# Attention scores in two rounded-fp32 parts on two row halves of TensorE, with value products in blocks of two key tiles

**Trace summary.** One profiled execution on the slowest core, in us unless ns is written; L12 is line 12 of the kernel. 1 busy time (PEld: TensorE's weight loads), 2 busy tenths in 40 slices (PEclk: granted clock), 3 DMA queues, 4 the chain that ended last, 5 costly groups with the idle time before them and its releaser, 6 DMA issues. The chain is left out here.

```text
span 1819.1 us, 33645 instructions
## 1 busy us (share of the span) xinstructions
PE 1733.7 (95%) x10572; PEld 1002.7 (55%) x10572; DVE 1034.3 (57%) x1712; ACT 988.7 (54%) x1453; POOL 787.0 (43%) x850
## 2 busy tenths in 40 slices
PE   3799999999999999999999989999999999999997
PEld 2333434334333343344344337888888888888886
DVE  2778878778787788788788833232323232323232
ACT  2376777677677577667677764333333333333332
POOL 4455655555555466455456312333323232324221
PEclk9799999999999999999999999999999999999998
DMA  4344334334434423433342431001101010101010
GB/s 128 114 124 128 96 121 136 94 111 130 118 99 126 133 87 123 127 112 104 118 127 88 137 102 53 24 30 41 46 24 46 23 46 23 46 23 46 0 47 23
DMA packets 147452, 151.16 MB, mean 83 GB/s; under 512 B 22700, under 2 KB 126828, under 8 KB 147340
## 3 DMA queue, kind: packets, MB, share of 16 engines
q1 hardware_dynamic: 147340, 149.52, 26.4%
HBM read 100.17 MB, written 48.28 MB: 82 GB/s over the span
## 5 line engine op out<-in xcount | busy, mean ns | idle before, releaser
L563 DVE TENSOR_REDUCE neg_max<-mx_ps 128x1 f32<-128x512 f32 x1024 | 679.8, 689 | 198.8 <-PE mx_ps L746 193.6
L464 ACT ACTIVATE probs<-sc_ps 128x1024 f32<-128x1024 f32 x512 | 520.0, 1021 | 236.0 <-PE sc_ps L715 235.0
L955 POOL TENSOR_TENSOR ssq<-ssq,sq 128x512 f32<-128x512 f32 x120 | 168.0, 1400 | 451.6 <-ACT sq L1003 451.6
L759 PE MATMUL av_ps<-probs,vx 128*32 128x256 f32 x4096 | 329.8, 395 | 0.0
L1031 DVE TENSOR_TENSOR h<-up_ps,silu 128x512 f32<-128x512 f32 x128 | 88.5, 692 | 412.6 <-PE up_ps L1100 341.3
L746 PE MATMUL mx_ps<-gu_n 99*128 99x512 bf16 x512 | 197.3, 392 | 26.4 <-DMA gu_n<-parts_d 16.2
L746 PE MATMUL mx_ps<-qk_odd 99*128 99x512 bf16 x512 | 198.5, 393 | 21.7 <-issue 17.1
L1001 ACT ACTIVATE hh<-h 128x512 fp32r<-128x512 f32 x128 | 80.9, 632 | 254.2 <-DVE h L1031 254.2
L1100 PE MATMUL gate_ps<-yh,wgu 128*128 128x512 f32 x512 | 199.3, 389 | 1.2 <-POOL power L944 1.2
L1088 PE MATMUL out_ps<-wp,hh 128*128 128x512 f32 x512 | 200.1, 391 | 0.4 <-DVE hl L1035 0.4
L1088 PE MATMUL out_ps<-wp,hl 128*128 128x512 f32 x512 | 199.3, 389 | 0.0
(11 more groups left out here) (102 smaller groups left out, 2385.7 us busy)
## 6 DMA issues: line engine op xcount, KB each, us to landing
parts_d<-parts SPq DMA_DIRECT2D x64, 384.0 KB, 2.5
gu_n<-parts_d SPq DMA_DIRECT2D x384, 64.0 KB
qk_odd<-parts_d SPq DMA_DIRECT2D x384, 64.0 KB
xs<-in_x_dram SPq DMA_DIRECT2D x16, 512.0 KB, 3.5
wf<-in_L_ffn_w_gate_up_dram SPq DMA_DIRECT2D x32, 256.0 KB, 3.0
y_d<-y_s SPq DMA_DIRECT2D x16, 512.0 KB, 3.3
yf<-y_d SPq DMA_DIRECT2D x16, 512.0 KB, 4.3
gu_n<-in_x_dram SPq DMA_DIRECT2D x8, 1024.0 KB, 7.4
```

What stands on the lines that cost most here:

```text
L464: act.activation(probs[:, k, 2 * half:2 * half + 2, :], sc_ps[j % 2][:, :, :], ACT.Exp).then_inc(exp_done, 1)
L563: dve.tensor_reduce(out=neg_max[:, par, i:i + 1], in_=mx_ps[i % 2][:, :], axis=AX.X, op=ALU.max, negate=True).then_inc(max_done, 1)
L759: last = pe.matmul(av_ps[32 * h:32 * h + 32, cols], vx[:, par, k, GH * g + h, :], probs[:, k, h, cols], start=(a == 0), stop=(k == TT - 1) ...
L955: pool.tensor_tensor(ssq[:, par, :], ssq[:, par, :], sq[:, f % 2, :], ALU.add).then_inc(ssq_done, 1)
```

**Old kernel.**

| | before |
|---|---|
| time, median of 3 runs | 1817.53 us (1816.84 to 1819.52) |
| the profiled execution | 1820.88 us, span 1819.1 us |
| TensorE busy | 1733.7 us (95%) |
| VectorE busy | 1034.3 us (57%) |
| ScalarE busy | 988.7 us (54%) |
| GpSimd busy | 787.0 us (43%) |
| share of 16 DMA engines, q1 | 26.4% |

**Task.**

```python
Q, K, V = (proj(Wq), proj(Wk), proj(Wv))          # [b, h, t, 16], fp32
att = jnp.einsum('bhqd,bhkd->bhqk', Q, K) * (1.0 / math.sqrt(Dh))
att = att + b[0]
att = att * m + (1.0 - m) * NEG_INF               # m: mask of the keys
att = jax.nn.softmax(att, axis=-1)
y = jnp.einsum('bhqk,bhkd->bhqd', att, V)
...
x = x + ffn(y)                                    # silu(gate) * up, rms norm, projection
```

**Change tried.** Queries and keys are split into two rounded-fp32 parts instead of three bf16 parts, with three products of 16 rows, two rows of bias and two of maxima: 52 rows. Even heads lie on partitions 0 to 51 and odd heads on 64 to 115, and matmuls that follow each other alternate between the halves. The value products of two key tiles come together, with 512 columns each, in units 2 and 6 of a step; before, there were eight pieces with 256 columns. GpSimd's splits have one subtraction (maxima: a copy and a subtraction). The transfers are regrouped; `neg_max` columns are ordered by the head's parity.

```diff
-Q_PART = (0, 0, 0, 1, 1, 2)
-K_PART = (0, 1, 2, 0, 1, 0)
-NPROD = len(Q_PART)
+NPROD = 3
 ROW_BIAS = NPROD * DH
-ROW_MAX = ROW_BIAS + 3
-ROWS = ROW_MAX + 3
+ROW_MAX = ROW_BIAS + 2
+ROWS = ROW_MAX + 2
+HALF = 64
...
-        parts = sb("parts", [P, 2, 3, T], BF16)
-        qk = (gu_n, sb("qk_odd", [P, 2, NH, T], BF16))
+        parts = sb("parts", [P, 2, 2, T], F32R)
+        qk = (qk_even, sb("qk_odd", [P, 2, HP, T], F32R))
...
-                pool.tensor_tensor(rest[:, :], qk_f[:, slot, :], parts[:, slot, 0, :], ALU.subtract).then_inc(split_step, 1)
...
+                pool.tensor_tensor(parts[:, slot, 1, :], qk_f[:, slot, :], parts[:, slot, 0, :], ALU.subtract).then_inc(qk_split, 1)
...
                 def probs_times_v():
-                    a = j - AV_LAG
-                    lag = 3 if a < 0 else 2
-                    if av if a < 0 else exp:
-                        values(s - lag, (st - lag) % NG, par if st >= lag else 1 - par, a % UNITS,
-                               batch if st >= lag else batch - 1)
+                    if j not in (2, 6):
+                        return
+                    lag = 3 if j == 2 else 2
+                    if av if j == 2 else exp:
+                        for k in ((2, 3) if j == 2 else (0, 1)):
+                            values(s - lag, (st - lag) % NG, par if st >= lag else 1 - par, k,
+                                   batch if st >= lag else batch - 1)
...
-                        for h in range(2):
-                            head = GH * g + 2 * hh + h
-                            last = pe.matmul(sc_ps[j % 2][:, h, :], qk[gpar][0:ROWS, 1, head, P * k:P * k + P],
-                                             qk[gpar][0:ROWS, 0, head, :], start=True, stop=True)
+                        pair = GP * g + hh
+                        for odd in (1, 0):
+                            rows = slice(HALF * odd, HALF * odd + ROWS)
+                            last = pe.matmul(sc_ps[j % 2][:, odd, :], qk[gpar][rows, 1, pair, P * k:P * k + P],
+                                             qk[gpar][rows, 0, pair, :], start=True, stop=True)
...
             def max_bank(s, par, st, i):
-                h, q = i // TT, i % TT
+                odd, pair, q = i % 2, GP * st + i // (2 * TT), i // 2 % TT
+                rows = slice(HALF * odd, HALF * odd + ROW_MAX)
                 wait(pe, max_done, GH * TT * s + i - 1)
-                pe.matmul(mx_ps[i % 2][:, :], qk[par][0:ROW_MAX, 0, GH * st + h, P * q:P * q + P],
-                          qk[par][0:ROW_MAX, 1, GH * st + h, :], start=True, stop=True).then_inc(max_scored, 1)
+                pe.matmul(mx_ps[i % 2][:, :], qk[par][rows, 0, pair, P * q:P * q + P],
+                          qk[par][rows, 1, pair, :], start=True, stop=True).then_inc(max_scored, 1)
-            def values(group, g, par, a, batch):
-                k, half = a // 2, a % 2
+            def values(group, g, par, k, batch):
                 wait(pe, exp_done, UNITS * group + 2 * k + 2)
...
-                cols = slice(T // 2 * half, T // 2 * (half + 1))
                 for h in range(GH):
-                    last = pe.matmul(av_ps[32 * h:32 * h + 32, cols], vx[:, par, k, GH * g + h, :], probs[:, k, h, cols],
-                                     start=(a == 0), stop=(k == TT - 1), tile_position=(0, 32 * h),
+                    last = pe.matmul(av_ps[32 * h:32 * h + 32, :], vx[:, par, k, GH * g + h, :], probs[:, k, h, :],
+                                     start=(k == 0), stop=(k == TT - 1), tile_position=(0, 32 * h),
                                      skip_group_check=True)
                 last.then_inc(av_done, 1)
```

More of the change, by code:

```diff
@@ L41 @@
 ROUND_UP = 257.0 / 512.0
-Q_PART = (0, 0, 0, 1, 1, 2)
-K_PART = (0, 1, 2, 0, 1, 0)
-NPROD = len(Q_PART)
+NPROD = 3
 ROW_BIAS = NPROD * DH
-ROW_MAX = ROW_BIAS + 3
-ROWS = ROW_MAX + 3
+ROW_MAX = ROW_BIAS + 2
+ROWS = ROW_MAX + 2
+HALF = 64
+HP = NH // 2
+GP = GH // 2
+LOADS = 10
 SHIFT = 2.0 ** 20
@@ L64, in wait, with attention @@
         eng.sem_inc(passed, 1)
-def attention(nc, x, mask, wq, wk, wv, b, w_gate_up, w_proj, parts_d, bias_d, y_d, wgu_d, wp_d, gu_n, gu_in):
+def attention(nc, x, mask, wq, wk, wv, b, w_gate_up, w_proj, parts_d, bias_d, y_d, wgu_d, wp_d, gu_n, qk_even, gu_in):
     with ExitStack() as ctx:
@@ L75, in attention @@
         ident = sb("ident", [P, P])
-        w_nat = sb("w_nat", [P, 3, CT, C])
         w_h = sb("w_h", [P, 3, CT, C], F32R)
@@ L81, in attention @@
         bias_f = sb("bias_f", [NB, 2, T])
-        bias_p = sb("bias_p", [NB, 3, T], BF16)
+        bias_p = sb("bias_p", [NB, 2, T], F32R)
         xs = sb("xs", [P, CT, T])
@@ L87, in attention @@
         qk_f = sb("qk_f", [P, 2, T])
-        rest = sb("rest", [P, T])
-        parts = sb("parts", [P, 2, 3, T], BF16)
-        qk = (gu_n, sb("qk_odd", [P, 2, NH, T], BF16))
-        shift_row = sb("shift_row", [3, T], BF16)
-        zero = sb("zero", [P, 1])
+        parts = sb("parts", [P, 2, 2, T], F32R)
+        qk = (qk_even, sb("qk_odd", [P, 2, HP, T], F32R))
+        shift_row = sb("shift_row", [2, T])
         vx = sb("vx", [P, 2, TT, NH, 2 * DH])
@@ L96, in attention @@
         max_f = sb("max_f", [GH * TT, P])
-        max_r = sb("max_r", [GH * TT, 2, P])
-        max_p = sb("max_p", [GH * TT, 3, P], BF16)
+        max_p = sb("max_p", [GH * TT, 2, P], F32R)
         probs = sb("probs", [P, TT, GH, T])
+        w_nat = probs[:, 0:3, 0, :].rearrange("p i (k c) -> p i k c", k=CT)
         av_s = sb("av_s", [P, NG, T])
@@ L222, in _ @@
                 for side, row in enumerate((ROW_BIAS, ROW_MAX)):
-                    sp.dma_start(qk[par][row:row + 3, side, :, :],
-                                 shift_row[:, :].unsqueeze(1).broadcast_to([3, NH, T])).then_inc(shift_in, 16)
+                    for odd in range(2):
+                        sp.dma_start(qk[par][HALF * odd + row:HALF * odd + row + 2, side, :, :].bitcast(F32),
+                                     shift_row[:, :].unsqueeze(1).broadcast_to([2, HP, T])).then_inc(shift_in, 16)
             sp.wait_ge(x_split, CT)
@@ L231, in store_parts @@
                 wait(sp, qk_split, tile + 1, sp_passed)
-                sp.dma_start(parts_d[par, i // 2, :, P * (i % 2):P * (i % 2) + P, :].rearrange("s c t -> c s t"),
-                             parts[:, i % 2, :, :]).then_inc(parts_out[i % 2], 16)
+                for part in range(2):
+                    sp.dma_start(parts_d[par, i // 2, HP * (i % 2):HP * (i % 2) + HP, DH * part:DH * part + DH, :],
+                                 parts[:, i % 2, part, :].bitcast(F32)).then_inc(parts_out[i % 2], 16)
             def load_side(par, side, g):
[L236 to L240, removed]
+                for odd in range(2):
+                    dst = qk[par][HALF * odd:HALF * odd + ROW_BIAS, side, GP * g:GP * g + GP, :].bitcast(F32)
+                    src = parts_d[par, side].rearrange("(h o) r t -> o r h t", o=2)[odd, :, GP * g:GP * g + GP, :]
+                    both, lead = ((0, 2 * DH) if side == 0 else (DH, 0))
+                    sp.dma_start(dst[both:both + 2 * DH], src).then_inc(qkx_in[par][g], 16)
+                    sp.dma_start(dst[lead:lead + DH], src[0:DH]).then_inc(qkx_in[par][g], 16)
             def load_bias(batch, par, g):
-                sp.dma_start(qk[par][ROW_BIAS:ROW_BIAS + 3, 1, GH * g:GH * g + GH, :],
-                             bias_d[batch].unsqueeze(1).broadcast_to([3, GH, T])).then_inc(qkx_in[par][g], 16)
+                for odd in range(2):
+                    row = HALF * odd + ROW_BIAS
+                    sp.dma_start(qk[par][row:row + 2, 1, GP * g:GP * g + GP, :].bitcast(F32),
+                                 bias_d[batch].unsqueeze(1).broadcast_to([2, GP, T])).then_inc(qkx_in[par][g], 16)
             def load_qkx(batch, par, g):
@@ L258, in load_max @@
                 wait(sp, max_split, group + 1, sp_passed)
[L259 to L264, removed]
+                for odd in range(2):
+                    for i in range(2):
+                        row = HALF * odd + ROW_MAX + i
+                        sp.dma_start(qk[par][row:row + 1, 0, GP * g:GP * g + GP, :].bitcast(F32),
+                                     max_p[GP * TT * odd:GP * TT * odd + GP * TT, i, :].bitcast(F32)).then_inc(max_in, 16)
+            sp.wait_ge(bias_step, 3)
+            sp.dma_start(bias_d, bias_p[:, :, :].bitcast(F32)).then_inc(bias_stored, 16)
             sp.wait_ge(bias_stored, 16)
@@ L271, in _ @@
                 for i in range(2):
-                    sp.wait_ge(parts_out[i], 16 * side + 16)
+                    sp.wait_ge(parts_out[i], 32 * side + 32)
                 for g in range(NG):
@@ L295, in body @@
                     for i in range(2):
-                        wait(sp, parts_out[i], 32 * batch + 64, sp_passed)
+                        wait(sp, parts_out[i], 64 * batch + 128, sp_passed)
                     load_qkx(batch + 1, 1 - par, 0)
@@ L348, in split_qk @@
```

(73 more changed lines are left out.)

**Estimate beforehand.** TensorE and VectorE were taken to pace attention closely, VectorE limiting plain units. Gains of 3.6, 2.0, 0.8 and 1.3 us against 8.2 lost gave net +0.5 us per batch, +8 over 16: 1825 us, range 1755 to 1885.

**Outcome.** Slower: a run takes 7.9% more time than it did.

| | before | after |
|---|---|---|
| time, median | 1818.53 us (1816.84 to 1820.48, 4 runs) | 1963.46 us (1953.83 to 1970.71, 4 runs) |
| span of the profiled execution | 1819.1 us | 1965.2 us |
| granted TensorE clock, 400 to 1000 us | 0.98 | 0.87 |
| banks of maxima reduced, 400 to 1000 us | 605 | 536 |

The changed kernel takes 1.079 times as long (95% interval 1.075 to 1.084), 145 us more. All of it lies in the attention stage: the last output tile of the attention is written at 1077.8 us of the trace before and at 1225.1 us after, 147 us later. A batch has 64 banks, so it took 600 x 64 / 605 = 63.5 us and takes 600 x 64 / 536 = 71.6 us.

A forecast was written before the change was run, and what follows sets the result against it.

The forecast's parts named there:

- the clock: Attention stage: 5% of TensorE's time was lost to the clock; with TensorE setting less of the time, 1.3 us per batch return.
- VectorE as the limit of a plain unit: Attention's plain units: VectorE reduces two banks in 1.34 us of 1.54, so each unit can shrink by 0.20 at most.
- The holes behind the blocks: Behind value lumps of 1.85 us, VectorE takes about 2.7 us for work of 1.34: 1.15 lost, eight times per batch.
- the shorter units and the holes come out nearly even: Attention, per batch: gains of 3.6, 2.0, 0.8 and 1.3 us against 8.2 lost in holes, net +0.5 us.
- the clock of 0.95 that the forecast started from: Granted TensorE clock read in the attention stretch before the change, taken as 5% of TensorE's time lost.
- GpSimd and the transfers: GpSimd work and transfers: both lose work, but off the path; no size given.

**Why the prediction was wrong.**

1825 us with a range of 1755 to 1885 us was forecast, 1963.46 us was measured. That it would be slower was close to an even guess (0.48 against 0.42 for faster, 8 us of 1818), and it came true for another reason than the one given, so the direction was luck.

- **The step that failed is the clock.** The forecast counted 1.3 us per batch back, because TensorE would set less of the time. Instead the granted clock between 400 and 1000 us fell from 0.98 to 0.87, and a batch took 71.6 us against 63.5. This is the main cause. The value blocks (16 value matmuls of 512 columns on 128 rows, eight blocks per batch) show the price: one takes 1.92 us at 2.4 GHz and 2.65 us in the mean, so by an estimate 128 blocks take 128 x 0.73 = 93 us more. With the score matmuls made twice in those of the 32 units of a batch that have neither a block nor a projection, which only adds work, the clock was 0.97 and the time 1875.34 us, 88 us less.
- **Why the clock fell.** Not because of idle time alone: with blocks of two key tiles, no row halves and one score matmul of a unit cut short, TensorE waited 48.8 us of 600 for VectorE before banks of maxima, the scores from which VectorE takes the row maxima (47.2 in the changed kernel), and the clock was 1.00 and the time 1777.81 us. The same matmuls cut from 99 and 102 rows to 50 and 52, with type, order, number and columns kept, gave a clock of 0.80 and 1998.03 us, at shorter waits, 33.8 us. With row halves but the value products in small pieces between them the clock was 0.98 and the time 1823.55 us. So the clock fell where units held only matmuls on about 50 rows, with waits for VectorE between them. The blocks took the 128-row value products out of these units; the row halves took half the rows and a part of TensorE's time. That the rows count is shown; how much the waits add is not, since the repeated scores fill the waits and put more rows to work at once. The Trainium skill, "TensorE: Matmul & The Clock Gate", section "What's actually happening", says that the gate is set by how busy the array has been recently. The trace agrees that the clock has two levels and comes back under work (0.50 in a value block, 1.00 behind it), but two kernels that differ in the rows alone had 1.00 and 0.80: there the measurement decides.
- **VectorE as the limit of a plain unit was right, its size a little off.** The forecast was that a unit without a value block, a projection or a transpose, 1.54 us long, could give back at most 0.20 us, whatever the row halves save, since VectorE's two reductions take 1.34 us. It is 1.28 us now, 0.26 less, with the reductions back to back: six of them take 3.85 us.
- **The holes behind the blocks were right at full clock.** The forecast was a hole of about 2.7 - 1.34 = 1.4 us in VectorE's work behind each block; it is 1.58 us behind a block of 1.92 us, but 2.71 us behind one of 3.05 us. That the shorter units and the holes come out nearly even was right as well, as far as blocks without row halves show it: VectorE then waited 109.5 us per 629 banks for its maxima between 400 and 1000 us, and 107.3 us per 605 before, 11.1 and 11.4 us per batch of 64. The kernel before has four waits of TensorE at the turn of its loop in this stretch, 11.1 us, which are in VectorE's waits too, so the blocks by themselves cost a little.
- **A gain was missed.** The blocks halve the value matmuls. With the blocks alone the waits of about 2.8 us at the start of every second batch are gone, the instruction transfers fall from 1.46 to 0.41 MB, and the kernel takes 1795.73 us against 1817.01 us of the kernel before, measured beside it. The changed kernel has that gain too, and loses it many times over. These waits are also behind the clock of 0.95 that the forecast started from: the one batch read for it holds a wait of 2.72 us, with a clock of 0.52 behind it, while from 400 to 1000 us the clock was 0.98, which by an estimate left 0.02 x 63.5 = 1.3 us per batch to win, no more than was counted.
- **GpSimd and the transfers** were forecast to lose work off the path. GpSimd's busy time fell from 787.0 to 605.0 us; the transfers fell in packets, from 147340 to 108176, but not in bytes, 149.52 and 158.49 MB. In the changed kernel the listed waits of TensorE between 400 and 1000 us are for VectorE alone.
- **What stays open.** With the scores made twice the kernel is still 80 us above the one with the blocks alone. In it are the added matmuls (making the scores three times cost a further 18 us), a part of the waits at the turn of the loop (3 of 2.70 to 3.13 us between 60 and 1060 us), what is left of half clock, and the matmuls in rounded fp32: from the second bank of maxima to the value products 0.43 us against 0.31 in the kernel before, and 0.31 to 0.32 with row halves in bf16. Their shares weren't measured apart. Row halves in bf16 took 1904.63 us at a clock of 0.88, so rounded fp32 is not needed for the loss of clock; the 59 us between them and the changed kernel were not taken apart either.

**What to carry to other kernels.**

Halving the rows of a contraction so that two matmuls fit side by side was not free on an engine that waits for another: look at the granted clock in short stretches of the trace, and try matmuls on more rows between the small ones. A value product in small pieces held the clock here (0.98) that the same product in blocks lost (0.87). And count instructions: a loop body that no longer waits at its turn was worth more here (21 us, with the blocks alone) than the packing of the array (no gain, with the row halves alone).

**What the hardware showed that was not expected.**

- The granted clock followed the rows of the matmuls: 1.00 with 99 and 102 rows, 0.80 with 50 and 52, the matmuls otherwise the same; 220 us.
- Added matmuls made the kernel faster by 88 us, with the clock up from 0.87 to 0.97.
- Matmuls on the two row halves do run at once when nothing stops them: with the scores made three times, seven matmuls of 512 columns started in 623.86 - 623.05 = 0.81 us, 0.116 us each, against 0.22 for one of before. The Trainium skill, "TensorE: Matmul & The Clock Gate", section "Part 3: Packing small matmuls — row/col tiling", has matmuls in different row groups overlapping; the trace agrees. In the changed kernel a unit's four took 0.66 us with the change of layout behind them, and the order within the pair made no difference (1964.23 us).
- A wait of 2.72 us at the turn of the loop, by the transfers one for instructions, was followed by about 7 us with the clock at 0.52, so it cost more than its length.
